# Delta-rule attention and FP4 feed-forward: the state update with plain keys stationary and a masked W moving, in a new order of work

**Trace summary.** One profiled execution on the slowest core, in us unless ns is written; L12 is line 12 of the kernel. 1 busy time (PEld: TensorE's weight loads), 2 busy tenths in 40 slices (PEclk: granted clock), 3 DMA queues, 4 the chain that ended last, 5 costly groups with the idle time before them and its releaser, 6 DMA issues.

```text
span 1543.2 us, 97724 instructions
## 1 busy us (share of the span) xinstructions
PE 1395.9 (90%) x44194; PEld 930.6 (60%) x44194; DVE 1232.8 (80%) x3229; ACT 764.8 (50%) x2387; POOL 942.7 (61%) x2060
## 2 busy tenths in 40 slices
PE   4689999999999999999999999999999999999886
PEld 2455666666666566666666666666666666666653
DVE  5778788888888888888888888878888888888863
ACT  4345455555555545544555554554555555545331
POOL 5665656666666666666666666656666666666420
PEclk9679999999999999999999999999999999999897
DMA  4232333333333332333333233333333333333310
GB/s 134 50 64 46 77 69 61 72 72 55 73 74 63 62 79 64 64 72 72 56 72 76 56 68 79 70 54 76 65 62 73 74 62 64 79 73 52 66 31 10
DMA packets 450817, 101.84 MB, mean 66 GB/s; under 512 B 407264, under 2 KB 433504, under 8 KB 450400
## 3 DMA queue, kind: packets, MB, share of 16 engines
q1 hardware_dynamic: 450400, 95.59, 31.2%
HBM read 53.59 MB, written 41.94 MB: 62 GB/s over the span
## 4 chain that ended last, share of the span: by engine, by line
PE 37%; POOL 34%; DVE 12%; issue 8%; ACT 6%; DMA 2%; SPq 1%; POOLq 0%; ACTq 0%; DVEq 0%
PE ps_f L1044 9%; PE ps_c L1051 6%; PE ps_qk L1011 5%; POOL newton L585 3%; POOL newton L584 3%; POOL newton L587 3%; PE ps_c L1193 3%; POOL prod L361 3%; POOL prod L367 2%; PE ps_qk L1031 2%; PE ps_tr L1025 2%; POOL pack L530 2%; PE ps_tr L1037 2%; POOL S_old L575 2%; POOL rn L588 2%
## 5 line engine op out<-in xcount | busy, mean ns | idle before, releaser
L1044 PE MATMUL ps_f<-wguT,xqT 128*128 128x512 f32 (+1 forms) x768 | 353.7, 584 | 15.3 <-ACT hqT L675 15.2
L1051 PE MATMUL ps_c<-wdT,hqT 128*128 128x256 f32 (+1 forms) x768 | 215.1, 408 | 1.2 <-ACT hqT L675 1.0
L1044 PEld LDWEIGHTS ps_f<-wguT,xqT 128*128 128x128 f32 x768 | 131.7, 191 | 107.0 <-issue 65.6
L367 POOL TENSOR_TENSOR prod<-ta,mid 128x64 f32<-128x64 f32 (+1 forms) x192 | 112.6, 604 | 114.8 <-DVE mid L1376 114.7
L584 POOL TENSOR_TENSOR newton<-ss,rn 128x32 f32<-128x32 f32 x192 | 90.0, 469 | 110.5 <-DVE rn L1614 100.5
L1051 PEld LDWEIGHTS ps_c<-wdT,hqT 128*128 128x128 f32 (+1 forms) x768 | 131.5, 190 | 39.4 <-issue 22.5
L1031 PEld LDWEIGHTS ps_qk<-KQ,S 32*32 32x32 f32 x8192 | 88.7, 108 | 110.2 <-issue 90.5
L1031 PE MATMUL ps_qk<-KQ,S 32*32 32x32 f32 x8192 | 107.4, 196 | 38.6 <-issue 36.6
L1193 PE MATMUL ps_c<-wprojT,oxT 128*128 128x512 f32 x256 | 134.2, 649 | 4.3 <-issue 2.8
L792 ACT ACTIVATE xn_a<-xa,ln_a 128x256 f32<-128x256 f32 x64 | 38.5, 601 | 199.7 <-POOL ln_a L522 199.7
L1025 PE MATMUL ps_tr<-W,ktm 32*32 32x32 f32 x8192 | 95.5, 196 | 29.8 <-issue 29.8
(11 more groups left out here) (172 smaller groups left out, 3361.0 us busy)
## 6 DMA issues: line engine op xcount, KB each, us to landing
gram_dram<-gram SPq DMA_DIRECT2D x64, 256.0 KB, 3.6
lane<-gram_dram SPq DMA_DIRECT2D x64, 256.0 KB
ta_dram<-ta SPq DMA_DIRECT2D x64, 256.0 KB, 3.3
tpa<-ta_dram SPq DMA_DIRECT2D x512, 32.0 KB, 2.3
xc<-in_x SPq DMA_DIRECT2D x64, 128.0 KB, 3.0
xa<-in_x SPq DMA_DIRECT2D x64, 128.0 KB, 3.3
out_dram<-outb SPq DMA_DIRECT2D x64, 128.0 KB
wprojT<-in_w_proj SPq DMA_DIRECT2D x1, 800.0 KB, 4.9
```

The costliest lines, as they stand in the source:

```text
L367: return eng.tensor_tensor(products(m, w), cells(o, o, (ROW, w), (1, w), (0, w)), y.unsqueeze(1).broadcast_to([P, w, w, w]), ALU.mult)
L1044: last = nc.tensor.matmul(FFN_BANKS[i][:, 0:hi - lo], xqT[:, c, :], wguT[:, c, lo:hi], start=(c == 0), stop=(c == KC - 1))
L1051: last = nc.tensor.matmul(ps_c1[:, 0:D], hqT[0:w, c, :], wdT[0:w, c, :], start=(c == 0), stop=(c == FC - 1))
```

**Old kernel.**

| | busy us | share of the span |
|---|---|---|
| TensorE matmuls (PE) | 1395.9 | 90% |
| TensorE weight loads (PEld, beside the matmuls) | 930.6 | 60% |
| VectorE (DVE) | 1232.8 | 80% |
| GpSimd (POOL) | 942.7 | 61% |
| ScalarE (ACT) | 764.8 | 50% |

**Reference program.**

```python
x = x + attention(layernorm(x))     # below
x = x + ffn(layernorm(x))           # gate 256->704, up 256->704, silu(gate)*up, down 704->256

# attention, per head, over the 1024 steps in order (S is 16x16):
a, b = sigmoid(x @ Wg.T + bg), sigmoid(x @ Wb.T + bb)      # q and k are L2-normalised
Sk = einsum('bhij,bhj->bhi', S, k)
S  = a*(S - b*Sk[..., :, None]*k[..., None, :]) + b*v[..., :, None]*k[..., None, :]
o  = einsum('bhij,bhj->bhi', S, q)
# every linear layer of the ffn quantises x and w to FP4 in blocks of 16:
scale = max(max|xb| / 6, 1e-12);  q = nearest of (0, .5, 1, 1.5, 2, 3, 4, 6), with sign, * scale
```

**Modification.** The update no longer masks the keys. Before, ScalarE made two masked copies of the decayed keys, and 64 matmuls in two halves had these as the stationary operand and W as the moving one, 32 columns each. Now the plain decayed keys are stationary (`kt`, in two buffers), ScalarE makes two masked copies of W straight from the solve's bank, and 32 matmuls in one piece have 64 moving columns each. The number of products is the same. The banks of PSUM are given out anew, three pieces of the work on the inverse and the keys (`eights_c`, `whole_a`, `key_ends`) go from GpSimd to VectorE, and `residual` goes from VectorE to GpSimd. The order of the pieces on all engines is new, and with it which semaphore waits are written out.

```diff
-        kt = sb("kt", [P, D])
+        kt = sb("kt", [P, 2, D])
-        ktm = sb("ktm", [P, 2, D])
+        Wm = sb("Wm", [P, H8, 2, Q32])
...
-            def update(half):
-                for c, d, rows, cols in groups(half):
-                    pair = slice(c * Q32, (c + 1) * Q32)
-                    last = nc.tensor.matmul(ps_tr[rows, cols], ktm[rows, d, pair], W[rows, pair], start=True, stop=True)
+            def update(m):
+                for c in range(H8):
+                    for r in range(QUADS):
+                        last = nc.tensor.matmul(ps_c1[quad(r), c * 2 * Q32:(c + 1) * 2 * Q32], kt[quad(r), m & 1, c * Q32:(c + 1) * Q32],
+                                                Wm[quad(r), c].rearrange("p d e -> p (d e)"), start=True, stop=True)
                 return last
...
-            def masked_keys(m):
-                for d in range(2):
-                    last = nc.scalar.activation(ktm[:, d], kt[:], ACT.Identity, scale=pm[:, d:d + 1])
-                last.then_inc(ktm_ready, 1)
+            def mask_w(m):
+                for d in range(2):
+                    last = nc.scalar.activation(Wm[:, :, d], ps_c1[:, 0:D].rearrange("p (c e) -> p c e", c=H8), ACT.Identity,
+                                                scale=pm[:, d:d + 1])
+                last.then_inc(wm_ready, 1)
...
-            def eights_c(m):
-                pool.wait_ge(eights_2, m + 1)
-                left(nc.gpsimd, 0, 4)
-                left(nc.gpsimd, 1, 4).then_inc(eights_3, 1)
-
-            def whole_a(m):
-                pool.wait_ge(eights_ready, m + 1)
-                right(nc.gpsimd, 0, 8).then_inc(whole_1, 1)
-
-            def key_ends(m):
-                pool.wait_ge(tok_ready, m + 1)
-                pool.wait_ge(ktm_ready, m)
-                nc.gpsimd.tensor_tensor(kt[:].rearrange("p (h j) -> p h j", h=H), raw[:, m & 1].rearrange("p (h j) -> p h j", h=H),
-                                 over(tok[:, m & 1, 2], DH), ALU.mult).then_inc(kt_ready, 1)
+            def eights_c(m):
+                dve.wait_ge(eights_2, m + 1)
+                left_by_k(nc.vector, 0, 4)
+                left_by_k(nc.vector, 1, 4).then_inc(eights_3, 1)
...
+            def whole_a(m):
+                dve.wait_ge(eights_ready, m + 1)
+                right_by_k(nc.vector, 0, 8).then_inc(whole_1, 1)
...
+            def residual(m):
+                pool.wait_ge(rg_ready, m + 1)
+                nc.gpsimd.tensor_tensor(R[:], vb[:, m & 1], rg[:, KQ_K], ALU.add).then_inc(r_ready, 1)
...
             def turn(n):                     # TensorE
+                at(n + 1, gram_high)
+                at(n - 1, read_low)
+                at(n + 2, project_qk)
+                at(n + 1, gram_low)
+                at(n - 3, turn_xq)
+                at(n - 4, turn_hq)
                 at(n - 3, gate_up_2)
-                at(n + 1, gram_low)
+                at(n - 1, solve_high)
                 at(n - 3, gate_up_0)
                 at(n - 1, solve_low)
                 at(n - 3, gate_up_1)
-                at(n - 1, spread_decays)
-                at(n - 1, solve_high)
+                at(n, spread_decays)
+                at(n - 1, update_all)
+                at(n + 3, turn_xn_a)
+                at(n + 2, project_vg)
+                at(n - 1, attend_high)
                 at(n - 4, down_low)
                 at(n - 1, attend_low)
                 at(n - 4, down_high)
-                at(n - 1, attend_high)
-                at(n + 2, project_vg)
                 at(n - 1, turn_o)
-                at(n - 1, update_high)
-                at(n - 1, update_low)
-                at(n + 3, turn_xn_a)
+                at(n, read_high)
                 at(n - 1, attention_out)
-                at(n, read_low)
-                at(n + 3, project_qk)
-                at(n, read_high)
-                at(n - 2, turn_xq)
-                at(n - 3, turn_hq)
-                at(n + 2, gram_high)
```

More of the change, by code:

```diff
@@ L533, in masked @@
                                                ALU.mult)
[L535 to L546, removed]
@@ L737, in keep_down_1, with spread_c, half_tanh, squares @@
                 turned_wide(wdT[:, :, 1 * P:2 * P], FFN_BANKS[0:2]).then_inc(down_w1_kept, 1)
+            def spread_c(m):
+                act.wait_ge(x2_ready, m + 1)
+                spread(x2[:, m % X2], ln_c, junk_c).then_inc(var_c, 1)
+            def half_tanh(m):
+                if at_an_end(m):
+                    act.wait_ge(z_ready, m + 1)
+                nc.scalar.activation(half_t[:], z[:], ACT.Tanh, scale=0.5).then_inc(tanh_ready, 1)
+            def squares(m):
+                act.wait_ge(qk_projected, m + 1)
+                nc.scalar.activation(sq[:], ps_tr[:], ACT.Square).then_inc(squared, 1)
+            def keep_xqT(m):
+                act.wait_ge(xq_turned, m + 1)
+                nc.scalar.copy(flat(xqT[:]), ps_qk[:, 0:D]).then_inc(xqT_ready, 1)
+            def normal_c(m):
+                act.wait_ge(rstd_c, m + 1)
+                nc.scalar.activation(xn_c[:], x2[:, m % X2], ACT.Identity, scale=ln_c[:, 4:5], bias=ln_c[:, 5:6]).then_inc(xn_c_ready, 1)
             def keep_hqT(m):
@@ L741, in keep_hqT, with keep_gram @@
                 turned_wide(hqT[:], FFN_BANKS).then_inc(hqT_ready, 1)
+            def keep_gram(m):
+                if at_an_end(m):
+                    act.wait_ge(gram_stored, 16 * m)
+                    act.wait_ge(gram_half, m + 1)
+                    act.wait_ge(gram_done, m + 1)
+                nc.scalar.copy(gram[:], ps_vg[:]).then_inc(gram_ready, 1)
             def spread_a(m):
@@ L767, in silu, with keep_gc, keep_raw @@
                 nc.scalar.activation(gate[:, BANK:F], ps_f1[:, 0:G_HI], ACT.Silu)
                 nc.scalar.activation(gate[:, 0:BANK], ps_f0[:], ACT.Silu).then_inc(silu_ready, 1)
+            def keep_gc(m):
+                act.wait_ge(gc_done, m + 1)
+                act.wait_ge(s_decayed, m)
+                nc.scalar.copy(gcs[:], ps_c0[:, 0:H]).then_inc(gc_ready, 1)
+            def keep_raw(m):
+                act.wait_ge(kt_ready, max(m - 1, 0))
+                nc.scalar.copy(raw[:, m & 1], ps_tr[:, D:2 * D]).then_inc(raw_ready, 1)
@@ L867, in head @@
                 normal_a(2)
+                half_tanh(1)
+                decays(0)
                 keep_kp(1)
-                decays(0)
                 keep_xnT(2)
-                half_tanh(1)
                 keep_raw(1)
@@ L874, in head @@
                 spread_a(3)
+                decays(1)
+                normal_a(3)
+                keep_gc(0)
+                key_decays(0)
                 squares(2)
-                key_decays(0)
-                normal_a(3)
-                decays(1)
-                keep_xnT(3)
                 keep_kp(2)
@@ L895, in head @@
+                mask_w(0)
+                spread_a(5)
+                decays(2)
+                squares(3)
+                keep_gc(1)
                 keep_kp(3)
                 keep_oT(0)
+                key_decays(2)
                 keep_xnT(4)
+                half_tanh(3)
                 gu_b_magnitude()
+                keep_raw(3)
                 spread_c(0)
-                spread_a(5)
-                half_tanh(3)
-                masked_keys(1)
+                normal_a(5)
+                gu_a_magnitude()
@@ L935, in head @@
-                keep_gate_up_7()
+                keep_xqT(0)
                 keep_down_0()
+                mask_w(2)
+                normal_a(6)
                 keep_down_1()
+                decays(4)
+                keep_raw(5)
+                keep_kp(5)
+                keep_gc(3)
                 x_magnitude(1)
-                keep_kp(5)
-                half_tanh(5)
-                decays(4)
-                keep_xnT(6)
-                keep_raw(5)
                 silu(0)
                 keep_oT(2)
+                keep_xnT(6)
@@ L1036, in gram_of @@
                 for c, d, rows, cols in groups(half):
-                    last = nc.tensor.matmul(ps_tr[rows, cols], KP[rows, c, d].rearrange("p o s -> p (o s)"),
+                    last = nc.tensor.matmul(ps_vg[rows, cols], KP[rows, c, d].rearrange("p o s -> p (o s)"),
                                             KQ[rows, m % 3, :, c, d], start=True, stop=True)
@@ L1093, in turn_down_1, with gram_high, read_low, project_qk @@
                 transposed_wide(w_down_rows[:, 1 * F:2 * F], FFN_BANKS[0:2]).then_inc(down_w1_turned, 1)
-            def gate_up_2(m):
-                pe.wait_ge(xqT_ready, m + 1)
-                gate_up(2).then_inc(gu2_ready, 1)
+            def gram_high(m):
+                if at_an_end(m):
+                    pe.wait_ge(kp_ready, m + 1)
+                gram_of(m, 1).then_inc(gram_done, 1)
+            def read_low(m):
+                if at_an_end(m):
+                    pe.wait_ge(state_ready, m)
+                read_states(m, 0).then_inc(read_half, 1)
+            def project_qk(m):
```

(242 more changed lines are left out.)

1075 lines of the change are left out of this document (437 added, 638 removed).

**Predicted.** The prediction took TensorE to bound the kernel: the update's 0.55 us a tile saves 35 us over 64 tiles (45 at best), new and old waits net nothing, giving 1516 us, range 1490 to 1542.

**Outcome.** The changed kernel takes 1453.08 us in the median of four runs (1452.78 to 1459.21), against 1550.56 us for the kernel before beside it.

A forecast was written before the change was run, and what follows sets the result against it.

The forecast's parts named there:

- TensorE bounds the kernel in its steady turns: Steady turns: TensorE runs almost without a hole, so time taken out of its own pieces should shorten the span.
- the wait for the hidden activations: TensorE's wait for the turned hidden activations: the one wait for another engine worth naming, 13.7 us in 1200 us.
- The update's saving of 0.55 us a tile: Update on TensorE: from 1.45 us to about 0.9 with the fill, saving 35 us over 64 tiles.
- The widest case that I allowed: Update at 0.75 us if 64 columns cost no more than 32: 0.70 us a tile, 45 us over 64 tiles.
- Net nothing: Waits between engines: a few us of new ones against a few of the old ones gone, net nothing.
- The feared way out: VectorE in one fixed order hands work over late, TensorE waits over 0.7 us a turn more; slower had chance 0.11.
- the 512-element product: Product that VectorE takes over, reckoned at 679 ns, part of about 1.2 us more a tile on VectorE.

**Why the prediction was wrong.**

**The main cause.** The kernel before ran against two limits of nearly the same height, and the change lifted both. One was a closed ring of the fixed orders through GpSimd, VectorE and ScalarE: each piece waits for the one before it, the last releases the first of the next turn, and TensorE has no part in it. It took 22.7 us a turn (measured with TensorE's stream shortened). The other was TensorE's own stream, 22.3 us a turn (measured with the ring shortened), of which 1.0 to 1.1 us are stalls that all come at the same two places of 256 instructions. After the change the ring is off the path and the stream is shorter: 21.18 us a turn for 22.66, 1453.1 us for 1550.6. The numbers that show it: the new shape of the update alone (32 matmuls of 64 columns for 64 of 32, which computes other values) gave 5 us in the kernel before (1541.4 for 1546.6 us, the turn still 22.69 us, and TensorE with 6% of the chain that ended last). One of three Newton steps left out on GpSimd in the kernel before gave 22 us (1523.1 for 1545.5 us). That step left out and the new shape together gave 77 us (1468.7 us) with the old order kept. From the other side, the shape alone undone in the kernel after cost 72 us (1525.2 us), and what was left, all the rest of the change, was worth 21 us, about what the shortened ring gave.

**"TensorE bounds the kernel in its steady turns": half of it.** I read it from how full TensorE was and from the wait for the hidden activations, 13.7 us in 1200 us. But the page's chain already had 34% GpSimd and 12% VectorE against 37% TensorE. TensorE looked nearly full and was still held by the ring, because its own stalls filled most of the time that the ring would have made it wait. With the stalls gone, in the kernel before with the new shape alone, that wait was 68.5 us, not 13.7. By the argument as I gave it, the new shape alone would have brought 35 us in the old kernel; it brought 5.

**The term that was missing: the stalls called issue.** These are times in which TensorE stands still and no other engine is seen to hold it. In the list that gave the 13.7 us stood 29.8 and 23.8 us of them, the two largest entries, and the sum had no term for them. They fell from 1.02 to 0.52 us a turn, about 31 us over 64 tiles, more than the update's own 23 us. With the update as 128 matmul instructions instead of 64 in the new order they were 1.11 us a turn. That they come from the supply of instructions rests on the positions (all at the same two places of 256 instructions), the packets that bring them (landed 1.2 to 1.6 us before each restart, never less than 3.26 us apart) and on these runs; no run changed the supply itself.

**The update's saving of 0.55 us a tile: right way, too large.** I had 0.84 us plus filling for 32 matmuls of 64 columns. It is 0.36 us: 1.03 us from start to next start, 32 ns a matmul where I reckoned 26 by sharing the 105 ns of 64 columns among four groups of partitions. The widest case that I allowed, 64 columns at the price of 32, did not come true.

**"Net nothing" from old waits gone and new ones come: wrong.** Of the 1.48 us a turn, 0.31 us are waits of TensorE for other engines that ended, and 0.49 us are stalls. I had counted that GpSimd is relieved by over 2 us a turn and gave it no value, without a reason. That GpSimd was only 61% busy did not make it harmless, for it stood in the ring: in the kernel before, GpSimd also stood still 6.2 us a turn, mostly in round trips with VectorE that belong to the ring. In the kernel after, it stands still 6.8 us a turn, 5.2 us of it in one place, in front of the Newton steps, and it costs nothing there: GpSimd has 3% of the chain that ended last.

**The feared way out, VectorE late at 87% and the time near 1560 us: not in this order.** VectorE took 1.2 us a turn more, as reckoned, though the 512-element product took 1029 ns and not the 679 of the row that I read it from; it is now 90% busy over the span. From 200 to 1400 us TensorE waits for it twice, 3.5 us in all. In the old order the fear was right: the three pieces moved to VectorE and nothing else took 1604.3 us for 1546.6.

**What stays open.** The new order, the new banks, the masked copies of W in place of those of the keys, and the new homes of the pieces were not told apart within the new kernel, so which of them takes the ring off the path is not shown. The old order with the three pieces moved is slower, so these alone aren't it. About 0.3 us a turn, spread over Gram, state reads and the turning of the hidden activations, was measured and not explained.

**What to carry to other kernels.**

When the engine that seems to bound a kernel is nearly full but the chain of waits runs through others, there may be two limits, and lifting one alone shows little of what both are worth: compute the turn that each would give alone, and test them together (5 and 22 us apart were 77 us together here). Count the instructions of dense stretches on TensorE, not only their time: fewer, wider small matmuls paid once in the piece (0.36 us) and once more in the block stalls. Judge an engine's relief by whether it stands in the closed ring of the order, not by its busy share. A single swap in such a ring can cost far more than the wait that it is to take away: putting the second layer norm's scale ahead of the Newton steps cost 80 us, for a wait of 0.29 us a turn.

**What the runs showed of the hardware.**

- 64 TensorE instructions of 32x32 with 64 moving columns (two for each matmul) follow each other every 16.0 ns in the kernel after; with 32 columns it was 10.9 ns in the old update, with 16 columns 10.3 ns. So columns were nearly free up to 32 and no longer at 64, yet twice the columns cost half as much again and not twice.
- The packets that bring TensorE's blocks of 256 instructions never started less than 3.21 us apart in any of the eight traces, and dense stretches that use up a block sooner (1.39 us in the old update) had stalls in the middle of a piece, up to 2.0 us in the kernel before. This one wait of the kernel before shows how it looks in the timeline (start, duration, idle before it): the update's first 92 instructions, then 2.00 us of nothing, then its last 36.

```profile
1069.63 0.99 PE L1025 MATMUL ps_tr<-W,ktm 32*32 32x32 f32 x92
1072.62 0.71 PE L1025 MATMUL ps_tr<-W,ktm 32*32 32x32 f32 x36 [2.00 <-issue]
```

- The same small GpSimd instruction varied more than threefold with its moment in the turn: a Newton product of 128x32 took 0.25 us in one place and 0.88 us in another place of the kernel before, so this ring can't be added up from one duration of each kind. Here is a row of each, from GpSimd's timeline of the kernel before:

```profile
799.26 0.25 POOL L588 TENSOR_TENSOR rn<-newton,rn 128x32 f32<-128x32 f32 x1
...
801.61 0.88 POOL L588 TENSOR_TENSOR rn<-newton,rn 128x32 f32<-128x32 f32 x1
```
